# Attention and ternary feed-forward block: where the rounded part of each Gelu is made

**Profile.** The page is one execution under the profiler, slowest core; times in us unless marked ns, Lnnn a source line. Parts: engine busy times, 40 slices in busy tenths (PEclk is TensorE's granted clock), DMA queues, the critical chain, the costliest instruction groups (busy, mean ns, idle before and its releaser), DMA issues. The chain is left out here.

```text
span 423.1 us, 7853 instructions
## 1 busy us (share of the span) xinstructions
PE 379.0 (90%) x2554; PEld 173.4 (41%) x2554; DVE 348.1 (82%) x727; ACT 324.7 (77%) x388; POOL 150.3 (36%) x180
## 2 busy tenths in 40 slices
PE   3997999999999999999999999979698989999980
PEld 2763332322332322332322333223246668787750
DVE  5898888889988899988889988898956997959442
ACT  2367999999899999899999998967645555655550
POOL 4159114234311233510232500136276723627220
PEclk9997999999999999999999999989988999999995
DMA  5157396964610211410111200000000000000000
GB/s 156 32 157 215 99 307 169 294 213 120 181 37 3 60 48 37 112 37 0 44 59 47 74 2 0 2 0 2 2 2 0 2 0 2 25 0 25 2 25 25
DMA packets 18965, 27.67 MB, mean 65 GB/s; under 512 B 4436, under 2 KB 10196, under 8 KB 18932
## 3 DMA queue, kind: packets, MB, share of 16 engines
q0 software_dynamic: 7472, 15.48, 13.2%
q1 hardware_dynamic: 11468, 11.88, 9.7%
HBM read 20.00 MB, written 7.34 MB: 65 GB/s over the span
## 5 line engine op out<-in xcount | busy, mean ns | idle before, releaser
L623 ACT ACTIVATE p_sb<-ps 128x1024 f32<-128x1024 f32 x272 | 252.9, 1097 | 18.8 <-PE ps L1047 18.6
L1068 PE MATMUL ps<-p_sb,v_quad 128*9 128x512 f32 (+3 forms) x1280 | 147.4, 543 | 8.6 <-DVE p_sb L797 5.0
L797 DVE TENSOR_SCALAR p_sb<-p_sb 128x1024 f32<-128x1024 f32 x192 | 131.7, 711 | 18.8 <-ACT p_sb L623 18.4
L1047 PE MATMUL ps<-q_st,k_st 48*128 48x512 f32 (+3 forms) x640 | 114.8, 428 | 4.8 <-ACT p_sb L623 3.2
L1047 PEld LDWEIGHTS ps<-q_st,k_st 48*128 48x128 f32 x640 | 52.4, 186 | 110.3 <-ACT p_sb L623 96.6
L475 POOL DMA_DIRECT2D k_st<-k_parts x64 | 39.4, 628 | 53.8 <-PE ps L1047 45.9
L806 DVE SCALAR_TENSOR_TENSOR p_sb<-p_sb,msk 128x512 f32<-128x512 f32 (+1 forms) x80 | 48.0, 600 | 7.1 <-ACT p_sb L623 6.9
L461 POOL TENSOR_TENSOR rstd<-var_eps,neg_half 128x4 f32<-128x4 f32 x14 | 17.3, 1235 | 97.4 <-DVE var_eps L699 97.3
L678 ACT ACTIVATE gf<-ps,sc_sb 128x512 f32<-128x512 f32 x32 | 22.1, 690 | 35.8 <-PE ps L1144 35.8
L467 POOL DMA_DIRECT2D q_st<-q_parts x32 | 23.5, 750 | 63.1 <-PE ps L1047 48.9
L1068 PEld LDWEIGHTS ps<-p_sb,v_quad 128*9 128x9 f32 x1280 | 20.8, 89 | 57.2 <-issue 35.6
(11 more groups left out here) (116 smaller groups left out, 389.6 us busy)
## 6 DMA issues: line engine op xcount, KB each, us to landing
k_st<-k_parts POOLq DMA_DIRECT2D x64, 96.0 KB, 2.7
q_st<-q_parts POOLq DMA_DIRECT2D x32, 192.0 KB, 3.5
q_parts<-part SPq DMA_DIRECT2D x32, 64.0 KB
k_parts<-part SPq DMA_DIRECT2D x32, 64.0 KB
w_hi<-in_h POOLq DMA_DIRECT2D x1, 2048.0 KB, 14.6
w_all<-in_h SPq DMA_DIRECT2D x1, 2048.0 KB, 17.5
x_sb<-in_x SPq DMA_DIRECT2D x4, 256.0 KB, 3.7
q_parts<-part SPq DMA_DIRECT2D x32, 32.0 KB
```

What stands on the lines that cost most here:

```text
L623: act.activation(p_sb[:, s % PBUF, 2 * half:2 * half + 2, :], ps[:, slot:slot + 2, :], ACT.Exp, scale=SCALE).then_inc(exp_done, 1)
L797: i = dve.tensor_scalar(p, p, LO, HI, ALU.max, ALU.min)
L1047: i = pe.matmul(ps[:, 2 * SLOT[h] + bank, first:first + TILE - c0], k_st[rows, kb // NB, key:key + 128], q_st[rows, t, hp * TILE + c0:(hp ...
L1068: i = pe.matmul(ps[32 * head:32 * head + VW, B_ACC + t % 2, c0:], v_quad[:, kb, head, :], p_sb[:, s % PBUF, 2 * unit + bank, first:first + ...
```

**Timings so far.**

| | us |
|---|---|
| median of 3 runs | 425.7 |
| lowest and highest | 422.94, 426.71 |
| the profiled execution's own time | 424.92 |
| its span in the profile | 423.1 |

**Task.**

```python
def _tlin(x, w, s):
    return jnp.einsum('bsi,oi->bso', x, w) * s

def ffn(x, ...):
    h = jax.nn.silu(_tlin(x, w1_w, w1_s)) * _tlin(x, w2_w, w2_s)
    h = jax.nn.gelu(_tlin(h, h1_w, h1_s), approximate=False)
    h = jax.nn.gelu(_tlin(h, h2_w, h2_s), approximate=False)
    return _tlin(h, w3_w, w3_s)

x = x + _layernorm(attention(_layernorm(x, axis=-1), ...), axis=-1)
x = x + _layernorm(ffn(_layernorm(x, axis=-1), ...), axis=-1)
```

**Patch.** ScalarE computes each Gelu of h1 and h2 once, into g_f, and counts ff_act after it. VectorE then copies g_f into g_h, which rounds it to float32r, waits for its own copy on a new semaphore, and subtracts as before.

```diff
--- before.py
+++ after.py
@@ -302,6 +302,7 @@
         ff_mm = sem("ff_mm")
         ff_act = sem("ff_act")
         ff_dve = sem("ff_dve")
+        g_high = sem("g_high")
         g_low = sem("g_low")
         u_low = sem("u_low")
         uh_ready = sem("uh_ready")
@@ -667,7 +668,7 @@
                             act.wait_ge(yT_done, t)
                         act.activation(y_sb[:], bank, ACT.Copy, scale=sc_sb[:, 4 * MB:4 * MB + 1]).then_inc(ff_act, 1)
                     else:
-                        k, gen = {"h1": (2, 1), "h2": (3, 2)}[stage]
+                        k = {"h1": 2, "h2": 3}[stage]
 
                         other, before = earlier(("h1", "h2"), pos, len(g_f), 2 * MB)
                         used = done("low", t, kind, prev, other, before)
@@ -675,8 +676,7 @@
                             act.wait_ge(g_low, used)
 
                         scale = sc_sb[:, k * MB + m:k * MB + m + 1]
-                        act.activation(g_f[gelu_buffer(pos)][:], bank, ACT.Gelu, scale=scale)
-                        act.activation(g_h[gen][:, m, :], bank, ACT.Gelu, scale=scale).then_inc(ff_act, 1)
+                        act.activation(g_f[gelu_buffer(pos)][:], bank, ACT.Gelu, scale=scale).then_inc(ff_act, 1)
                     run_between(between, t, stage, m)
 
             ffn_tiles(act, scalar_segment)
@@ -943,6 +943,8 @@
                     elif stage in ("h1", "h2"):
                         gen = {"h1": 1, "h2": 2}[stage]
                         dve.wait_ge(ff_act, done("act", t, kind, prev, pos))
+                        dve.tensor_copy(g_h[gen][:, m, :], g_f[gelu_buffer(pos)][:]).then_inc(g_high, 1)
+                        dve.wait_ge(g_high, done("low", t, kind, prev, pos))
                         dve.tensor_tensor(g_l[gen][:, m, :], g_f[gelu_buffer(pos)][:], g_h[gen][:, m, :].bitcast(F32),
                                           ALU.subtract).then_inc(g_low, 1)
                     run_between(between, t, stage, m)
```

**After the run.** Slower: a run takes 1.8% more time than it did.

| | before | after |
|---|---|---|
| median, us | 425.2 | 432.36 |
| lowest and highest, us | 422.94, 426.71 | 431.83, 432.58 |
| span of the profile, us | 423.1 | 430.0 |

The kernel takes 1.0177 times as long, with a 95% interval of 1.0153 to 1.0201: 7.2 us more. The median before is 425.2 us with a fourth run; the prediction's 5.8 us were added to the 425.7 of the first three.

A forecast was written before the change was run, and what follows sets the result against it. TensorE was taken to bound the feed-forward part's middle, with VectorE close behind. Two tiles at 1.9 us gave 3.8, the stage from 330 to 350 us 2, first and last stages even: +5.8 us, 431.5 us, range 426.5 to 437.

The forecast's parts named there:

- VectorE's queue would hold up TensorE: Feed-forward part: where VectorE already works through a queue, each copy is all cost, 14 to 20 us over 32, partly hidden.
- A Gelu less on ScalarE brings nothing: Feed-forward part: ScalarE is not scarce, so removing 32 second Gelus of 0.68 us gains only where VectorE waited for ScalarE.
- On idle engines the exchange is even: For one Gelu on idle engines, 0.6 us is won and 0.5 lost before the subtract; first and last stages even.
- A copy costs 0.43 us or somewhat more: Each added VectorE copy, priced by the existing copy of the same shape and type: 0.43 us alone.
- The other price in the prediction, 0.62 us beside GpSimd: Mean price of the existing VectorE copy of the same shape and type when beside GpSimd: 0.62 us.
- The lag doesn't pass to the next tile: After each burst VectorE had 4 us idle (1.29 busy of 5.30), so a tile's lag ends there.
- The lag at the last g0h: Inside a tile's burst: about three copies precede the last g0h or are partly hidden; TensorE lags by some 0.8 us.
- The end of the tile: Final g2l run of a tile: three more copies cost 1.3 to 2.5 us, 0.4 to 1.6 beyond TensorE's new lag.
- The tile's sum: Loss per loop tile: 1.2 to 2.4 us, say 1.9, for two tiles 3.8.
- The stage ahead of the loop: From 330 to 350 us: five or six copies, no room on VectorE, TensorE's slack takes some; 2 us lost.
- The strongest counter-case: Feed-forward: earlier Gelus fill VectorE's gaps, g2l subtracts speed up off GpSimd's spans, TensorE's 0.9 us room holds: 426 us.

**Why the prediction was right, and which term was too small.**

The prediction was slower by 5.8 us, at 431.5 us; the kernel takes 432.36, 7.2 us more than 425.2. That VectorE's queue would hold up TensorE was foreseen; that about half of the loss in the loop tiles (the two middle tiles of the feed-forward part, 22 us each before) would come from one subtract a tile slowed beside GpSimd was not, and the size came out near in part by luck.

The cause. The copies went to VectorE, which in the feed-forward part works through bursts almost without room (15.22 of 16.80 us busy in a loop tile's burst before), and a lag there reaches TensorE. VectorE is busy for 20.5 us of each loop tile of now 24 us, after 16.4 of 22. Of the 6.9 us between the profiled spans, 4.07 lie in the two loop tiles and 2.25 in the stage ahead of them. One copy in eight, that of the first h2 block, carries most of the loop tiles' part, since it moves the subtract behind it into GpSimd's way: with that one block of each tile put back to two Gelus and no copy the kernel took 429.14 us, 3.9 us above the kernel before instead of 7.2. Three measurements show that VectorE's queue is the cause. With the copy on ScalarE and all else as in the change, the kernel took 425.91 us, 1.0015 of before (0.9998 to 1.0032). With both Gelus kept and 32 copies on VectorE that nobody reads it took 435.12 us, 1.0223 of before, and its loop tiles were as long as with the change, 24.16 and 23.96 us against 24.11 and 23.91. And TensorE's waits in the first loop tile are for what VectorE's queue delays: 1.18 us for g0l instead of 0.20, and 0.33 us for the last g2l, where it had waited for none.

A Gelu less on ScalarE brings nothing. This step held: ScalarE's 17.7 us of saved work turned into waiting for TensorE (52.7 us ahead of the Gelus, after 35.8).

On idle engines the exchange is even. This held: the last tile's stage, where VectorE waits for Gelus, went from 25.96 to 25.82 us. Where unread copies were added without moving the Gelu forward, that stage grew by 1.15 us, but 0.84 of that was a g1l subtract that had come to start behind a GpSimd instruction and took 1.53 us instead of 0.69. What the earlier Gelu pays back shows at the last wait, for g2l: 0.56 us with the change, 1.01 with the unread copies and 0.68 before.

A copy costs 0.43 us or somewhat more. This held for the copy's own time: 0.44 us (h2) and 0.50 us (h1) in the mean. The other price in the prediction, 0.62 us beside GpSimd, was too high as a mean; 32 copies took 14.9 us of the 14 to 20 that it gave.

The lag doesn't pass to the next tile. This held: VectorE still sits idle for 2.45 us early in the next tile's h1 run, and both loop tiles lose about the same, 2.09 and 1.98 us. The prediction had 1.9.

The lag at the last g0h (the rounded gating result, whose rest g0l GpSimd subtracts and TensorE waits for) was under-sized: it was put at 0.8 us and is 1.4 (TensorE's matmul behind g0l starts 16.91 us into the first loop tile, after 15.51). The 0.64 us that the prediction read as TensorE's wait there before is the weight load's; the matmul waited 0.20. The term counted copies only. It left out what a copy does to the instruction behind it: the g2l subtract of the first h2 block used to start 0.15 us before GpSimd's g0l and took 0.68 us; behind the copy it starts 0.29 us after g0l's start and takes 1.67. VectorE's casts thus run 1.70 us late, made of about 0.26 us from the h1 copies, 0.43 of this copy and 1.0 of the stretched subtract; the last g0l itself became 0.30 us shorter (1.37 after 1.67), so that 1.4 reach TensorE. This isn't only read from one line: the kernel before with one unread copy a tile, at this place, lost 1.39 and 1.41 us in the loop tiles for a copy of 0.41 us (428.19 us, 1.0054 of before, 1.0022 to 1.0085), and the change without this one copy lost only 0.70 and 0.59 us a tile (429.14 us, 1.0087), with TensorE's matmul behind g0l at 15.51 us into the tile, exactly as before. Where GpSimd was idle, in the stage ahead of the loop, the same unread copy left the subtract behind it at 0.68 us and cost 0.33 us. So the three copies counted in the 0.8 us would by themselves have cost TensorE some 0.4 us there, an estimate from 1.4 less the 1.0 of the stretch: the term came near because it was too high for what it counted and lacked what it didn't count. The Trainium skill, in "SBUF — State Buffer", section "Who interferes with whom", says that a VectorE instruction with two SBUF inputs contends with a GpSimd instruction that reads SBUF, and that the order of issue decides which of them blocks. The trace agrees: with the subtract first, g0l took 1.68 us and the subtract 0.68; with g0l first, g0l took 1.41 and the subtract 1.67, ending 0.55 us after it.

The end of the tile was sized about right: 0.4 to 1.6 us beyond TensorE's own lag were forecast, and it is 0.8 (ScalarE takes down's result 20.35 us into the stage, after 18.16: 2.19 us later, of which 1.4 was the lag). The g2l run grew by 1.2 us, from 2.98 to 4.2, a little less than the 1.3 to 2.5 forecast. The tile's sum, 1.9 us against 2.09 and 1.98, was right by luck in part: without the stretched subtract, which it didn't have, a tile would have lost about 1.1 us, an estimate from the same numbers.

The stage ahead of the loop was put at 2 us and took 2.25; its part at full clock in both kernels grew by 2.31 us, from 18.41 to 20.72. There VectorE was busy for 17.59 us already, and no subtract in that part became longer than before, so the queue argument is enough.

The rest, 0.72 us of the profiled spans, lies ahead of the first Gelu, where no copy runs yet. No run here ties it to the change: the four variants reach the same point at 319.60 to 320.81 us, whichever copies they have, after 318.99 for the kernel before.

The strongest counter-case, that the subtracts would run faster once moved against GpSimd's spans and the time stay at 426 us, went the other way: the move made one of them slower; what got shorter is the g0l beside it (1.41 us after 1.68) and the last g0l of a tile (1.37 after 1.67).

**What to carry to other kernels.**

Before moving work to another engine, don't weigh its busy share over the kernel but look at the queue where the work lands: here 15 us on an engine that was 82% busy cost 7 us, and the same copies on ScalarE, which had 35.8 us of waits and gave up a Gelu of about the same length for each, cost nothing. An added instruction also shifts the one behind it against the engine that it contends with; find what runs beside it in the timeline, since a shift of under half a microsecond can cost a full one.

**What the runs showed of the hardware.**

A single copy of 0.41 us cost a tile 1.4 us, since it reversed the order of two instructions on VectorE and GpSimd; where GpSimd was idle it cost 0.33 us. The copy itself wasn't slowed by the g0l that began under it (0.41 us), while the subtract behind it went from 0.68 to between 1.67 and 1.78 us. A copy isn't safe from this either. In the last tile of the kernel with one unread copy a tile, it starts 0.02 us behind GpSimd's add and takes 1.56 us instead of 0.41 (the timeline there, in columns of start us, us, engine and idle before):

```profile
407.34 1.29 POOL L526 TENSOR_TENSOR x<-x,o_y 128x512 f32<-128x512 f32 x1
407.36 1.56 DVE L948 CAST gx<-gf 128x512 fp32r<-128x512 f32 x1 [2.12 <-ACT g2h L680]
```

Two subtracts of the same shape thus differ by a factor of about 2.5 in one kernel, by what GpSimd does when they start.
